# A batch-norm gate chain moved ahead of a block's end, and column sums scaled on ScalarE and turned back

## The chip, the cores and the metric

The kernel runs on one core of a Trainium2 chip. The metric is the device time of one execution in microseconds (us); three executions of the kernel before took 827.94, 829.6 and 832.77 us, median 829.6. The engines are called by their functions: TensorE (PE, its weight loads PEld), VectorE (DVE), ScalarE (ACT), GpSimd (POOL) and SyncE (SP, which issues DMAs).

## The reference

A graph layer on 625 nodes and 20000 edges, 256 features, followed by a mixture of eight experts with two chosen for each node. Cut to what matters:

```python
h = concatenate([x[dst], x[src], edge_attr], axis=1)          # x: layer-normed nodes
gate = sigmoid(bn(silu(h @ W1f + b1f) @ W2f + b2f, g_int, beta_int))   # bn: mean, variance over all edges
msg = gate * (silu(h @ W1m + b1m) @ W2m + b2m)
agg = segment_sum(msg, dst, num_segments=625)
x1 = x + relu(xln + bn(agg, g_bn, beta_bn))                    # bn: mean, variance over the nodes
x2 = x1 + experts(layernorm(x1))                               # 8 experts, top 2, 256 -> 512 -> 256
```

The gate's batch norm needs the mean and the variance of every edge's gate product before the first sigmoid, so the edges are gone through twice; the second batch norm needs all sums before the first expert.

## The kernel before

Matrix products are made of three passes over a high and a low half of each operand (`PASSES`), six matmuls for a 256-deep product of 512 columns.

**The edge pass** takes the edges in 39 groups of 512 and a short group of 32. For a group, TensorE transposes the edge rows into the two banks `p_eaT`, forms the first layer in four banks `p_h1`, adds gathered rows, and forms the gate product in two banks `p_z` (L589). ScalarE applies Silu, splits high halves, copies gates to `zg_st` (L457); VectorE takes low halves, adds the gathered rows and takes the statistics of each group's gates (L498) into `gate_stats`. Gates and hidden values go to DRAM and come back by group, the first four while the pass still runs. At its end ScalarE casts the high halves of the first two groups' hidden values (`hidden_hi`, L350) and copies the short group's gates; GpSimd takes the low halves (`split_hidden`, L355).

**A block's end** stands between the passes: ScalarE, TensorE, VectorE and SyncE each drain and report, GpSimd releases all.

**The message pass** begins with the gate's batch norm: VectorE aggregates the statistics of all forty groups (L741), adds epsilon (L744), ScalarE takes the root (L729, after a table load for the root), VectorE finishes scale and shift in six small operations, ScalarE loads the sigmoid's table and applies it (L704). VectorE clears a zero tile (L757, L759), with which TensorE opens the sum banks (L853). Step g: VectorE forms the message `msgT` (L768) from the value product `p_v` (L822) and the gate; TensorE transposes it into `p_msg` (L833), forms the value product of group g+1, and adds the messages into the sums with one-hot matrices (L845).

**The third stage** transposes the sums (L1209) to take their statistics by feature, computes a scale and a shift by feature, spreads both over the nodes with transposes of a broadcast column (L1220), and has VectorE scale (L1074), shift (L1077), join (L1082) and add the residual (L1086), for tiles 0 to 2 first and for 3 and 4 later. Layer norm, transposes of the nodes (L1232), high halves on ScalarE (L965) and low halves on VectorE (L1069) follow; then the first expert's product in two halves of the nodes (L1251), a sum of both halves on GpSimd (L948), the logits (L1279), and the experts (L1251, L1267).

Every engine's order is written by hand; only semaphores tie them.

## Time and profile before

| | |
|---|---|
| median of three runs | 829.6 us (827.94 to 832.77) |
| profiled execution | 828.19 us, its span 826.4 us |
| PE busy | 780.1 us, 94% |
| DVE busy | 519.1 us, 63% |
| ACT busy | 450.7 us, 55% |
| POOL busy | 448.8 us, 54% |
| mean granted TensorE clock | 0.971 |

The span runs from the first to the last instruction; the execution's own time is 1.8 us longer. A granted clock of 1.00 is 2.4 GHz, 0.50 is 1.2 GHz. The busy shares are means over stages: in the long stretches TensorE is all but always busy, and its idle time gathers at the beginning and in two passages, around 484 us and 684 to 712 us.

### The profile page before, as it was taken

The page shows a single profiled execution, that of the slowest core. Times are in us where ns is not written, and L with a number is a line of the kernel's source. Part 1 is how long each engine was busy: PE and PEld are TensorE (multiplying, and loading weights), DVE is VectorE, ACT ScalarE, POOL GpSimd, SP SyncE. Part 2 cuts the span into 40 slices and gives each one's busy share as a digit, 9 for nine tenths or more (in the row PEclk, how much of TensorE's full clock was granted, in tenths as well). Part 3 has the DMA queues.
Part 4 walks back from the last instruction along what each step waited for, and adds up shares of the span by engine and source line. Part 5 has one row for each costly group of instructions (what it writes and reads, how often), then busy time and mean ns, then how long its engine had stood idle before and what let it go on. Part 6 is the DMA issues. An engine that isn't in the chain of part 4 may idle for free. (4 is left out here: it accounts for less than half of the span.)

```text
span 826.4 us, 14461 instructions
## 1 busy us (share of the span) xinstructions
PE 780.1 (94%) x4531; PEld 674.6 (82%) x4532; DVE 519.1 (63%) x897; ACT 450.7 (55%) x794; POOL 448.8 (54%) x381
## 2 busy tenths in 40 slices
PE   4869999999999999999999989999999994999998
PEld 3658888888888888888888878888888883899998
DVE  3346666566666565666655557778788877656664
ACT  2424555444555555455555467776767671747561
POOL 1377777777777777777777135555444461200000
PEclk9889999999999999999999989999999995999999
DMA  6779999999999999999999956666656642003101
GB/s 178 220 231 327 348 337 334 326 343 336 337 332 339 328 328 334 329 346 331 329 339 332 337 214 223 241 216 211 228 204 221 203 131 102 1 27 102 51 25 32
DMA packets 66430, 201.47 MB, mean 244 GB/s; under 512 B 9826, under 2 KB 17554, under 8 KB 66402
## 3 DMA queue, kind: packets, MB, share of 16 engines
q1 hardware_dynamic: 40266, 118.12, 40.5%
q0 software_dynamic: 25024, 81.94, 29.9%
q10 hardware_dynamic: 1112, 1.06, 0.5%
q8 instruction: 16, 0.26, 0.1%
q14 instruction: 12, 0.10, 0.0%
HBM read 155.93 MB, written 45.14 MB: 243 GB/s over the span
## 5 line engine op out<-in xcount | busy, mean ns | idle before, releaser
L119 POOL DMA_INDIRECT pre<-table_dst,idx x157 | 173.4, 1104 | 49.4 <-issue 47.5
L436 POOL DMA_INDIRECT from_src<-table_src,idx x157 | 156.3, 995 | 53.1 <-issue 47.0
L355 POOL TENSOR_TENSOR hvT_lo<-hv,hvT_hi 128x1024 fp32r<-128x1024 f32 x40 | 99.1, 2478 | 115.4 <-ACT hvT_hi L350 115.4
L567 PE MATMUL p_h<-eaT_hi,w_hi 128*128 128x512 f32 (+1 forms) x320 | 136.4, 426 | 1.5 <-DVE eaT_lo L492 1.5
L516 DVE TENSOR_TENSOR pre<-pre,from_src 128x512 f32<-128x512 f32 (+1 forms) x157 | 99.5, 694 | 50.2 <-DMA from_src<-table_src,idx 50.0
L567 PE MATMUL p_h<-eaT_hi,w_lo 128*128 128x512 f32 (+1 forms) x320 | 126.4, 395 | 0.0
L567 PE MATMUL p_h<-eaT_lo,w_hi 128*128 128x512 f32 (+1 forms) x320 | 126.1, 394 | 0.0
L530 DVE TENSOR_TENSOR h_lo<-h_full,h_hi 128x512 fp32r<-128x512 f32 (+1 forms) x80 | 54.4, 680 | 99.7 <-ACT h_full L471 99.5
L576 PEld LDWEIGHTS p_h<-ident,pre 128*128 128x128 f32 x628 | 79.5, 143 | 29.3 <-DVE pre L516 8.2
L576 PE MATMUL p_h<-ident,pre 128*128 128x128 f32 x628 | 96.3, 277 | 6.9 <-DVE pre L516 6.8
L470 ACT ACTIVATE h_hi<-p_h 128x512 fp32r<-128x512 f32 (+1 forms) x80 | 47.1, 589 | 95.8 <-PE p_h L576 95.8
L478 ACT ACTIVATE hv_st<-p_h 128x512 f32<-128x512 f32 (+1 forms) x80 | 47.1, 591 | 73.7 <-PE p_h L576 73.7
L457 ACT COPY zg_st<-p_z 128x512 f32<-128x512 f32 (+1 forms) x80 | 46.2, 578 | 62.0 <-PE p_z L589 62.0
L498 DVE BATCH_NORM_STATS2 gate_stats<-zg_st 128x512 f32 (+2 forms) x80 | 53.8, 678 | 34.0 <-ACT zg_st L457 33.8
L567 PEld LDWEIGHTS p_h<-eaT_hi,w_lo 128*128 128x128 f32 x320 | 61.0, 191 | 14.4
L768 DVE SCALAR_TENSOR_TENSOR msgT<-p_v,vecs,gate 128x512 f32<-128x512 f32 (+1 forms) x80 | 56.6, 735 | 24.0 <-ACT gate L704 15.1
L567 PEld LDWEIGHTS p_h<-eaT_hi,w_hi 128*128 128x128 f32 x320 | 61.0, 191 | 10.6 <-issue 1.9
L822 PE MATMUL p_v<-hvT_hi,w2v_hi 128*128 128x512 f32 (+1 forms) x160 | 67.0, 418 | 2.2 <-POOL hvT_lo L355 2.2
L567 PEld LDWEIGHTS p_h<-eaT_lo,w_hi 128*128 128x128 f32 x320 | 61.3, 192 | 8.9
L589 PE MATMUL p_z<-h_hi,w2g_hi 128*128 128x512 f32 (+1 forms) x160 | 66.1, 413 | 0.3 <-DVE h_lo L530 0.3
L822 PE MATMUL p_v<-hvT_lo,w2v_hi 128*128 128x512 f32 (+1 forms) x160 | 63.6, 397 | 0.0
L822 PE MATMUL p_v<-hvT_hi,w2v_lo 128*128 128x512 f32 (+1 forms) x160 | 63.4, 396 | 0.0
(211 smaller groups left out, 1684.6 us busy)
## 6 DMA issues: line engine op xcount, KB each, us to landing
h_val<-hv_st SPq DMA_DIRECT2D x40, 512.0 KB, 4.6
z_gate<-zg_st SPq DMA_DIRECT2D x40, 512.0 KB, 7.7
hv<-h_val SPq DMA_DIRECT2D x40, 512.0 KB, 4.4
gate<-z_gate SPq DMA_DIRECT2D x40, 512.0 KB, 3.3
ea<-in_edge_attr_dram SPq DMA_DIRECT2D x39, 512.0 KB, 7.0
raw<-in_L_ffn_W_dram SPq DMA_DIRECT2D x16, 512.0 KB, 4.7
pre<-table_dst,idx POOLq DMA_INDIRECT x157, 6.3
from_src<-table_src,idx POOLq DMA_INDIRECT x157, 6.7
```

The costliest lines, as they stand in the source:

```text
L119: pool.indirect_dma_start(pre[b][0:n, t, :], None, table_dst, bass.IndirectOffsetOnAxis(ap=idx[b][0:n, t:t + 1], axis=0)).then_inc(got_dst ...
L355: nc.gpsimd.tensor_tensor(hvT_hl[b % 2][1][:], hv[b][:], hvT_hl[b % 2][0][:], ALU.subtract).then_inc(hv_lo, 1)
L436: pool.indirect_dma_start(from_src[b][0:n, t, :], None, table_src, bass.IndirectOffsetOnAxis(ap=idx[b][0:n, T + t:T + t + 1], axis=0)).the ...
L470: nc.scalar.activation(h_hl[0][:, k, 0:w], p_h1[k][:, 0:w], ACT.Silu)
L498: nc.vector.bn_stats(gate_stats[:, j, bass.ds(g * 6, 6)], zg_st[par][:, j, 0:w]).then_inc(zg_stats, 1)
L516: nc.vector.tensor_tensor(pre[b][0:n, t, :], pre[b][0:n, t, :], from_src[b][0:n, t, :], ALU.add).then_inc(summed_ok, 1)
L530: nc.vector.tensor_tensor(h_hl[1][:, k, 0:w], h_full[k][:, 0:w], h_hl[0][:, k, 0:w], ALU.subtract).then_inc(h_lo_ok, 1)
L567: nc.tensor.matmul(p_h1[c][:, 0:w], w1_hl[wp][:, k, c * P:(c + 1) * P], eaT_hl[b % 2][dp][:, k, 0:w], start=n == 0, stop=False)
L576: last = nc.tensor.matmul(p_h1[c][:, t * TE:t * TE + n], pre[b][0:n, t, c * P:(c + 1) * P], ident[0:n, 0:n], start=False, stop=t == len(ro ...
L589: last = nc.tensor.matmul(p_z[j][:, 0:w], w2g_hl[wp][:, k, j * P:(j + 1) * P], h_hl[dp][:, k, 0:w], start=n == 0, stop=n == 5)
L768: nc.vector.scalar_tensor_tensor(out=msgT[:, j, 0:w], in0=p_v[j][:, 0:w], scalar=vecs[:, 3, j:j + 1], in1=gate[b][:, j, 0:w], op0=ALU.add, ...
L822: last = nc.tensor.matmul(p_v[j][:, 0:w], w2v_hl[wp][:, k, j * P:(j + 1) * P], hvT_hl[par][dp][:, k, 0:w], start=n == 0, stop=n == 5)
```

## The change

Three edits belong to the first passage, two to the second.

1. `value_layer` (the old `second_layer` of the message pass) is called for group 0 in the edge pass, behind the gate product of the last full group and ahead of the short group. It writes to the transposing banks, now `p_tr`, which are kept over both passes and also serve as `p_msg`. For it, ScalarE's two casts move ahead of the last full group's value Silu.
2. `join_statistics` aggregates the statistics of the first 38 groups, in two halves, ahead of the short group, and writes them back as one slot; the last aggregate reads three slots (18 numbers) in place of forty (240).
3. The gate chain stands at the end of the edge pass, ahead of the block's end, with the loading of both tables; a last activation on a tile `warm2` brings in the sigmoid's. The zero tile stays behind the block's end.
4. ScalarE scales and shifts the transposed sums into `yT`; TensorE turns them back into five banks `p_back`; VectorE's scale and shift steps go.
5. ScalarE takes the first two hidden pieces of expert 0, and the second root, ahead of the last two node tiles' high halves.

```diff
+        def value_layer(pe, p_v, g, par, w=G):
+            pe.wait_ge(hv_lo, g + 1)
+            for j in range(KF):
...
@@ ScalarE, edge pass
+                        if last and b == 2:
+                            for n in range(2):
+                                hidden_hi(act, 0, n)
...
-                    for b in range(2):
-                        hidden_hi(act, 0, b)
                     copy_gates(NG - 1, NQUAD - 1, 3, w=LAST)
+                    nc.scalar.activation(warm[:], warm[:], ACT.Sqrt)
+                    act.wait_ge(chain, 2)
+                    nc.scalar.activation(tmp[:, 0, :], tmp[:, 0, :], ACT.Sqrt).then_inc(std2_ok, 1)
+                    nc.scalar.activation(warm2[:], warm2[:], ACT.Sigmoid)
@@ VectorE, edge pass
+                        if last and b == 2:
+                            join_statistics()
...
+                        for j in range(KF):
+                            for h in range(2):
+                                nc.vector.bn_aggr(part_mv[:, j, h, :], gate_stats[
+                                    :, j, h * half * 6:(h + 1) * half * 6]).then_inc(part_ok, 1)
...
                     gate_statistics(NG - 1, 1, LAST)
+                    dve.wait_ge(vec_ok, 1)
+                    dve.wait_ge(zg_stats, KF * NG)
+                    dve.wait_ge(part_ok, 2 * KF + 3)
+                    for j in range(KF):
+                        last = nc.vector.bn_aggr(mv[:, j, :], gate_stats[:, j, (NF - 2) * 6:NG * 6])
...
@@ TensorE, edge pass
                         second_layer(g, w)
+                        if last and b == 2:
+                            pe.wait_ge(eaT_lo, KF * NG)
+                            value_layer(pe, p_eaT, 0, 0)
@@ TensorE, message pass
-                    second_layer(0, 0)
-
                     pe.wait_ge(zero_ok, 2)
@@ ScalarE, third stage
+                    act.wait_ge(scale_ok, 1)
+                    act.wait_ge(shift_ok, 1)
+                    for lo, up, part, first in ((0, ND, 0, 0), (ND, 4, 0, 0), (4, NT, 1, 4)):
+                        for k in range(KF):
+                            nc.scalar.activation(yT[:, k, lo * TP:up * TP],
+                                                 p_aggT[k][part][:, (lo - first) * TP:(up - first) * TP], ACT.Identity,
+                                                 bias=bn_col[:, 4, k:k + 1],
+                                                 scale=bn_col[:, 2, k:k + 1]).then_inc(yT_ok, 1)
...
+                    hidden(0, 0, first=True, start=True, of=slice(0, 1))
+                    ln_root(1, ND, NT)
+                    hidden(0, 0, first=True, start=True, of=slice(1, 2))
+                    nodes_hi(ND, NT)
+                    hidden(0, 0, first=True, start=True, of=slice(2, NH))
@@ VectorE, third stage
                     def join(t):
-                        dve.wait_ge(scaled, t + 1)
-                        dve.wait_ge(shifted, t + 1)
-                        nc.vector.tensor_tensor(dev[:, t, :], dev[:, t, :], xln[:, t, :], ALU.add).then_inc(joined, 1)
+                        dve.wait_ge(back_psum, t + 1)
+                        nc.vector.tensor_tensor(dev[:, t, :], p_back[t], xln[:, t, :], ALU.add).then_inc(joined, 1)
@@ TensorE, third stage
+                    for t in range(NT):
+                        pe.wait_ge(yT_ok, KF * (1 + (t >= ND) + (t >= 4)))
+                        if t == ND:
+                            pe.wait_ge(b1T_ok, 1)
                         for k in range(KF):
-                            last = nc.tensor.transpose(to[:, k * P:(k + 1) * P],
-                                                       bn_col[:, n, k:k + 1].broadcast_to((P, TP)), ident[:])
+                            last = nc.tensor.transpose(p_back[t][:, k * P:(k + 1) * P],
+                                                       yT[:, k, t * TP:(t + 1) * TP], ident[:])
+                        last.then_inc(back_psum, 1)
```

Where this moves instructions, by the order of the built programs (line numbers of each kernel's own). ScalarE, from the last full group's Silu to the first gate of the message pass, before (`hv_st` is the value Silu, `hvT_hi` the cast, `zg_st` the gate copy; the two branches are the block's end):

```order
L449 CAST eaT_hi<-p_eaT 128x32 x2
L478 ACTIVATE hv_st<-p_h 128x512 x2
L457 COPY zg_st<-p_z 128x512 x2
...
L350 CAST hvT_hi<-hv 128x1024 x2
L457 COPY zg_st<-p_z 128x32 x2
L386 UNCONDITIONAL_BRANCH
L699 UNCONDITIONAL_BRANCH
L727 ACT_TABLE_LOAD
L727 ACTIVATE warm<-warm 125x1
L729 ACTIVATE tmp<-tmp 128x2
L704 ACT_TABLE_LOAD
L704 ACTIVATE gate<-gate,tmp 128x512 x2
```

and now:

```order
L470 CAST eaT_hi<-p_tr 128x32 x2
L352 CAST hvT_hi<-hv 128x1024 x2
L502 ACTIVATE hv_st<-p_h 128x512 x2
...
L478 COPY zg_st<-p_z 128x32 x2
L508 ACT_TABLE_LOAD
L508 ACTIVATE warm<-warm 125x1
L510 ACTIVATE tmp<-tmp 128x2
L511 ACT_TABLE_LOAD
L511 ACTIVATE warm<-warm 125x1
L407 UNCONDITIONAL_BRANCH
L763 UNCONDITIONAL_BRANCH
L768 ACTIVATE gate<-gate,tmp 128x512 x2
```

The casts stand ahead of the last full group's Silu and no longer ahead of the short group's gate copy; both table loads and the root stand ahead of the block's end, and the sigmoid directly behind it.

TensorE, from the last full group's gate product to the first transposes of messages, before (`p_v` the value product; the first and last matmul of each run of twelve or of the short group are shown):

```order
L589 MATMUL p_z<-h_hi,w2g_lo 128x512
L567 MATMUL p_h<-eaT_hi,w_hi 128x32
...
L589 MATMUL p_z<-h_hi,w2g_lo 128x32
L386 UNCONDITIONAL_BRANCH
L811 UNCONDITIONAL_BRANCH
L822 MATMUL p_v<-hvT_hi,w2v_hi 128x512
...
L822 MATMUL p_v<-hvT_hi,w2v_lo 128x512
L853 MATMUL p_agg<-zeros_r 125x512 x3
L833 MATMUL p_msg<-ident,msgT 128x128 x8
```

and now:

```order
L652 MATMUL p_z<-h_hi,w2g_lo 128x512
L386 MATMUL p_tr<-hvT_hi,w2v_hi 128x512
...
L386 MATMUL p_tr<-hvT_hi,w2v_lo 128x512
L630 MATMUL p_h<-eaT_hi,w_hi 128x32
...
L652 MATMUL p_z<-h_hi,w2g_lo 128x32
L407 UNCONDITIONAL_BRANCH
L854 UNCONDITIONAL_BRANCH
L882 MATMUL p_agg<-zeros_r 125x512 x3
L864 MATMUL p_tr<-ident,msgT 128x128 x8
```

Twelve matmuls have moved from behind the block's end to ahead of the short group; behind the block's end TensorE begins with the zero fill.

VectorE in the third stage, from the shift by feature to the first low half of the nodes, before:

```order
L1045 TENSOR_TENSOR bn_col<-vecs,bn_col 128x2
L1074 TENSOR_TENSOR dev<-agg,p_h 125x256 x3
L1077 TENSOR_TENSOR xln<-xln,p_b 125x256 x3
L1082 TENSOR_TENSOR dev<-dev,xln 125x256 x3
L1086 SCALAR_TENSOR_TENSOR x_sb<-dev,x_sb 125x256 x3
L1051 BN_STATS ln_stats<-x_sb 125x6 x3
L1054 BN_AGGR ln_mv<-ln_stats 125x2 x3
L1056 TENSOR_SCALAR ln_std<-ln_mv 125x3
L1074 TENSOR_TENSOR dev<-agg,p_h 125x256 x2
```

and now:

```order
L1093 TENSOR_TENSOR bn_col<-vecs,bn_col 128x2
L1123 TENSOR_TENSOR dev<-p_h,xln 125x256
L1123 TENSOR_TENSOR dev<-p_b,xln 125x256
L1123 TENSOR_TENSOR dev<-p_a,xln 125x256
L1127 SCALAR_TENSOR_TENSOR x_sb<-dev,x_sb 125x256 x3
L1099 BN_STATS ln_stats<-x_sb 125x6 x3
L1102 BN_AGGR ln_mv<-ln_stats 125x2 x3
L1104 TENSOR_SCALAR ln_std<-ln_mv 125x3
L1123 TENSOR_TENSOR dev<-p_y,xln 125x256
```

Three scalings and three shifts are gone ahead of the statistics, and one join stands behind them in place of two scalings; the joins read the banks that TensorE fills from `yT`.

## Rows read from the trace of the kernel before

**Rows 1.** Windows by stage: span; busy PE, PEld, DVE, ACT, POOL; granted clock; DMA.

```profile
486.10:490.90 4.80, 4.80 (x11) 3.80 (x12) 4.05 (x11) 3.42 (x6) 2.89 (x2) 0.50 0.48 174
...
496.00:676.00 180.00, 176.58 (x1077) 154.81 (x1076) 139.74 (x190) 132.82 (x187) 93.06 (x38) 1.00 0.62 215
...
700.10:706.00 5.90, 5.87 (x22) 5.87 (x23) 3.93 (x14) 0.21 (x1) 0.00 (x0) 0.50 0.00 0
...
712.40:823.40 111.00, 110.94 (x851) 109.90 (x851) 66.51 (x138) 63.36 (x138) 0.01 (x1) 1.00 0.13 42
```

**Rows 2.** Timeline, TensorE, end of the edge pass: start, us, line, operation.

```profile
478.47 0.39 PE L589 MATMUL p_z<-h_hi,w2g_lo 128*128 128x512 f32 x1
...
478.70 0.18 PE L567 MATMUL p_h<-eaT_hi,w_hi 128*128 128x32 f32 x1
...
483.63 0.26 PE L589 MATMUL p_z<-h_hi,w2g_lo 128*128 128x32 f32 x1
...
486.10 0.80 PE L822 MATMUL p_v<-hvT_hi,w2v_hi 128*128 128x512 f32 x1 [2.21 <-POOL hvT_lo L355]
...
491.96 1.23 PE L833 MATMUL p_msg<-ident,msgT 128*128 128x128 f32 x8
```

**Rows 3.** Timeline, ScalarE and VectorE, from the last gates to the first message.

```profile
484.46 0.28 ACT L457 COPY zg_st<-p_z 128x32 f32<-128x32 f32 x2
...
485.60 1.28 ACT L727 ACT_TABLE_LOAD   x1 [0.86 <-PEq L386]
...
485.64 2.33 DVE L741 BATCH_NORM_AGGREGATE mv<-gate_stats 128x2 f32<-128x240 f32 x2 [0.67 <-PEq L386]
...
488.43 0.20 ACT L729 ACTIVATE tmp<-tmp 128x2 f32<-128x2 f32 x1 [1.34 <-DVE tmp L744]
...
488.65 1.28 ACT L704 ACT_TABLE_LOAD   x1
...
489.48 0.48 DVE L757 MEMSET zeros<- 125x512 f32 x1
...
489.95 1.52 ACT L704 ACTIVATE gate<-gate,tmp 128x512 f32<-128x512 f32 x2
...
491.06 1.41 DVE L768 SCALAR_TENSOR_TENSOR msgT<-p_v,vecs,gate 128x512 f32<-128x512 f32 x2 [0.64 <-ACT gate L704]
```

**Rows 4.** Groups by form, 686 to 700: busy, mean ns, idle before.

```profile
L1036 DVE BATCH_NORM_AGGREGATE bn_mv<-bn_st 128x2 f32<-128x12 f32 x2 | 0.3, 201 | 0.0
```

**Rows 5.** Timeline, TensorE, two restarts early in the kernel.

```profile
36.87 0.77 PE L567 MATMUL p_h<-eaT_hi,w_hi 128*128 128x512 f32 x1 [1.49 <-DVE eaT_lo L492]
...
40.42 0.40 PE L567 MATMUL p_h<-eaT_hi,w_lo 128*128 128x512 f32 x1
...
49.76 3.67 PE L576 MATMUL p_h<-ident,pre 128*128 128x128 f32 x16 [4.58 <-DVE pre L516]
...
54.22 0.40 PE L589 MATMUL p_z<-h_lo,w2g_hi 128*128 128x512 f32 x1
```

**Rows 6.** Timeline, ScalarE, VectorE and GpSimd around the short group.

```profile
476.12 0.60 ACT L478 ACTIVATE hv_st<-p_h 128x512 f32<-128x512 f32 x1 [1.24 <-PE p_h L576]
...
478.13 0.70 DVE L498 BATCH_NORM_STATS2 gate_stats<-zg_st 128x6 f32<-128x512 f32 x1 [3.53 <-ACT zg_st L457]
...
482.58 1.98 ACT L350 CAST hvT_hi<-hv 128x1024 fp32r<-128x1024 f32 x2
...
483.70 4.67 POOL L355 TENSOR_TENSOR hvT_lo<-hv,hvT_hi 128x1024 fp32r<-128x1024 f32 x2 [24.27 <-ACT hvT_hi L350]
```

**Rows 7.** The chain that ended last, second passage: start, us, what.

```profile
690.14 0.81 PE p_h L1220 x2
...
690.97 1.08 DVE dev L1074 x3
...
696.46 0.65 DVE dev L1074 x2
...
707.97 4.45 POOL xnT L948 x5
```

More of the change, by code:

```diff
@@ L836, in step @@
                         if not (last and b == 3):
-                            second_layer(g + 1, (b + 1) % 2, LAST if last and b == 2 else G)
+                            value_layer(pe, p_v, g + 1, (b + 1) % 2, LAST if last and b == 2 else G)
                         pe.load(flags, active[:, bass.ds(g * NT, NT)])
@@ L1087, in residual @@
                                                        in1=x_sb[:, t, :], op0=ALU.max, op1=ALU.add).then_inc(x1_ok, 1)
-                    dve.wait_ge(st_psum, 1)
-                    for t in range(ND):
-                        scale(t)
-                    dve.wait_ge(st_psum, 2)
-                    for stage in (shift, join, residual):
+                    for stage in (join, residual):
                         for t in range(ND):
```

132 lines of the change are left out of this document (65 added, 67 removed).

## The prediction

> **What bounds the kernel now.** I read four views. First the windows by stage: in the message pass TensorE is busy 176.6 of 180 us, and from the expert logits to the end 110.9 of 111 us [rows 1]. A delay or gain at the start of either stretch therefore moves the end by as much. What can change lies in the two passages between, where TensorE waits; the change touches exactly these. Second, the timeline of TensorE around the end of the edge pass [rows 2]: the last 512-wide gate product is issued at 478.47, the short group of 32 edges runs from 478.70 to 483.89, the first value product only at 486.10, and the first transposes of messages at 491.96. Third, the other engines there [rows 3]: what the transposes wait for is the first message on VectorE at 491.06, and its row names the gate, not the value product, as the last to come. Fourth, the chain that ended last, in the second passage [rows 7]: VectorE's scale, shift, join and residual, then one GpSimd sum of the nodes, 4.45 us, then the logits.
>
> TensorE's clock matters in both. The value product of 486.10 ran at a granted 0.50, 1.2 GHz, until 490.9 and the first expert product at 0.50 until 706.0, 5.9 us after it began [rows 1]. In the early rows [rows 5] work that began at 36.87 is at 2.4 GHz at 40.42 (a 512-column product of 0.40 us in place of 0.77), 3.5 us later; sixteen transposes from 49.76 on have brought the clock up by 54.22, 4.5 us later. So four restarts took 3.5 to 5.9 us.
>
> **The change, first passage.** Times are those of the trace, carried on.
>
> The value product of group 0 goes ahead of the short group. At 2.4 GHz twelve products at 0.23 us (478.47 to 478.70) [rows 2] are 2.8 us. The short group keeps its 5.2 us, so it runs from 481.5 to 486.7 and not from 478.7 to 483.9. What the product leaves behind was not on the path: it ran beside the gate chain, and the message waited for the gate. The move alone gains nothing and starts the end of the chain 2.8 us later.
>
> For that the product must find its operand. ScalarE's two casts (1.98 us together) move to about 473.3, where ScalarE has gaps, 1.24 us before 476.12 among them; one activation slips by a microsecond that nobody waits for. GpSimd has then long been idle (24.3 us before its split); its first split, half of 4.67, is done at about 476.7, 2 us ahead of need [rows 6]. If that cover failed, TensorE would stand for the rest of the split, at most 2.3 us.
>
> The statistics of the first 38 groups are now aggregated ahead of the short group. An aggregate of 240 numbers takes half of 2.33 [rows 3], one of 12 takes 0.20 [rows 4]; in proportion four of 114 are some 2.6 us and three small operations 0.5. VectorE is idle 3.53 us there [rows 6]: nothing, or a few tenths on statistics that are needed much later.
>
> The gate chain, then. Before, the copies of the last gates waited behind the casts and ended at 484.74, 0.85 after the product; now, with the casts gone, 0.25 after it: 486.95. Behind it ScalarE needs two table loads of 1.28, and between and behind them three tiny activations of 0.20 (the square root of 488.43 is one) [rows 3]: 3.2 us, to 490.15. VectorE is quicker up to the root: statistics and two aggregates of 18 numbers at 0.2 [rows 4], ready at 487.8 against 488.45. In the kernel before the first load was hidden beside the long aggregate; there the root waited 1.34 for VectorE [rows 3]. The shorter aggregate makes the load the longer side, so of some 2 us saved on VectorE most is lost.
>
> Then comes the end of the block, where all engines meet; the sigmoid stands behind it. Before, the gate copy ended at 484.74 and the first instruction behind the barrier began at 485.60 [rows 3], 0.86 at most, and statistics and a store issue came between; I take 0.45: 490.6. Behind it VectorE must still clear its zeros and convert them, 489.48 to 490.42, and then spends 0.64 us before the message [rows 3]; in the old order the clearing lay ahead, beside ScalarE's second load. Now 490.6 + 0.95 + 0.64 gives a first message at 492.2; ScalarE's sigmoid half, about 0.8, runs beside it. That is **1.1 us later** than 491.06. Bounds: +0.5 (barrier 0.2, and 0.3 of the 0.64 really the gate's) to +1.5 (barrier 0.86).
>
> The clock. Before, the half clock was spent on the value product, under the gate chain, and full speed was back as the message came. Now TensorE has 32-column work from 481.5 and none from 486.7; its next work is the zero fill of the sums, behind VectorE's zeros, at about 491.6. It starts at 1.2 GHz, as at 486.10. With the 3.5 to 5.9 us of the restarts it reaches 2.4 GHz between 495.1 and 497.5. From the transposes at 493.1 on TensorE bounds the pass, so half of the time until then is lost: 1.0 to 2.2 us. I take the restart at the same place, 4.8 us: **1.7 us lost**.
>
> First passage: +1.1 + 1.7 = **+2.8 us**, between +1.5 and +3.7.
>
> The row of transposes says more. After sixteen of them and nothing else the next products but one take 0.40 us: transposes do bring the clock up here [rows 5]. The Trainium skill, TensorE: Matmul & The Clock Gate, Part 4: PE-mode transpose, says that they do not engage the full clock; this trace disagrees, and the consequence has its place among the rivals.
>
> Each table load costs what its row shows, 1.28: the gate's activation follows the load of 488.65 at 489.95, with 0.02 between [rows 3]. The Trainium skill, ScalarE: Activation LUTs, What ACT_TABLE_LOAD costs, puts a switch at about 2.66 us with its drain; by it both switches would add 2.8 us to the sum, +5.1 in all. The row decides; loads that cost so much (831.2 + 2.8 = 834.0) keep one chance in a hundred, on the slower side.
>
> **The change, second passage.** Before: two transposes spread the scale (0.81 from 690.14), then VectorE runs four steps over three tiles, 0.33 us an operation (690.97, 1.08 for three) [rows 7], twelve operations to 694.97. Now ScalarE scales and shifts the transposed sums, TensorE turns them back, and VectorE keeps two steps of the four. The shift is known two small operations after the scale, about 690.5. ScalarE needs two activations of 375 columns for the first tiles. No row has them; the nearest is the gate's, 512 columns with both operands by column, 1.52 for two, 0.72 each after the overlap [rows 3]. In proportion 0.53, at most 0.72; I take 0.62: 691.75. Two transposes back cost 0.8 like those of 690.14: the first join at 692.55. TensorE delivers a pair about every 0.4, so the third join starts at 693.4 and the residuals end their turn at 694.75 instead of 694.97: 0.2 won. Then one join stands where two scalings (0.65, 696.46) held the reciprocal up [rows 7]: 0.3 won. Together **-0.5 us**; between -0.1 (0.72 per activation and transposes a little slower) and -1.0.
>
> ScalarE's new order (two hidden pieces ahead of the last node copies) lets TensorE resume the first expert product sooner, but the logits wait for GpSimd's sum, from 707.97 to 712.42 [rows 7], which hangs on the last node split, not on ScalarE's pieces. I give it nothing; TensorE will wait longer in front of the logits instead. SP's queue keeps its instructions and their order, and GpSimd has one small memset more at the very start, before any edge.
>
> **Sum.** +2.8 - 0.5 = +2.3 us. The profiled execution took 828.2 (span 826.4 and 1.8 around it): 830.5. The three runs have their median at 829.6, 1.4 above it; the middle of all four is 828.9. I carry the sum to that: **831.2 us**.
>
> **Rivals.** (1) About level, 0 to +1.2. The clock is back after 3.5 us (1.0 lost), the message is late by 0.5, the second passage gives 1.0: +0.5, 829.4. For it: one restart did it in 3.5. Against: the two restarts behind quiet stretches like this one took 4.8 and 5.9. Chance 0.25.
> (2) Slower. The first step of the message pass runs wholly at 1.2 GHz. Its eight transposes take 0.23 (3.67 for 16) instead of 0.15 (1.23 for 8): +0.6; its twelve products 0.43 instead of 0.23, as 486.10 shows beside 478.47: +2.3; its sums, as many columns as four products: +0.8. With the message 1.1 late and 0.5 won: +4.3, 833.2; against the median 829.6 just over half a per cent if the runs lie as high. It decides this way if full speed comes later than some 9 us after the zero fill; the four restarts speak against it, the waits between the products of that step for it. Chance 0.15. The rule of the Trainium skill, TensorE: Matmul & The Clock Gate, Part 4: PE-mode transpose, would bring just this; the row at 49.76 speaks against it.
> (3) Faster by more than 4.1 us. All of the second passage's bound (1.0) with no loss in the first is not a quarter of that; it needs a saving that no row shows. Chance 0.05.
> (4) The move does not happen as written: the split is late and TensorE stands in front of the early product. The message and the clock then cost as above and up to 2.3 more. Chance 0.02.
>
> **How the numbers follow.** Forecast 0.52, level 0.25, slower clock 0.15, faster 0.05, late split 0.02, dear loads 0.01. Half a per cent, 4.1 us, is about what a measurement of this kernel tells from no change. The forecast's own bounds (+0.5 to +3.6) and the level case lie inside it. Within 0.5%: 0.79 (forecast, level and late split); slower 0.16; faster 0.05. Range: low end from the level case on a low run, 828.4; high end from the slower case, 834.0.
>
> **What would show it.** Right: an early value product at 0.23 us apiece; a short group some 2.8 us later; the first message about 13.7 us after the last long gate product is issued (now 12.6, 478.47 to 491.06, and 1.1 more); the second value product of the pass at 0.43 for most of its length; the first join some 1.6 us after the old first scaling, the first expert product 0.5 sooner after the barrier; a longer wait in front of the logits. Wrong: TensorE at full clock when the first messages come, a second value product at 0.23 throughout, a first sigmoid less than 3 us behind the short group's end (forecast 3.9, now 6.1); or gaps in front of the early product.

## The result, and the profile after

The changed kernel took 833.22 us (median of 20 executions, 829.73 to 837.09), the kernel before 830.75 us in 20 executions beside them: a ratio of 1.0031, 95% interval 1.0015 to 1.0046, or 2.5 us slower (1.2 to 3.8). The forecast was +2.3 us. The profiled execution took 835.41 us (span 833.5), 7.2 more than that of before. The table, made from these two profiles, shows that most of this surplus over 2.5 arose outside the two passages.

| stretch of the profile (us) | before | after | difference |
|---|---|---|---|
| start to the issue of the last long gate product | 478.47 | 480.19 | +1.72 |
| from there to the second group's message transposes | 18.32 | 20.96 | +2.64 |
| from there to the first transposes of the sums | 189.21 | 189.39 | +0.18 |
| from there to the first logit product | 26.46 | 26.07 | -0.39 |
| from there to the end of the span | 113.94 | 116.89 | +2.95 |

The second and the fourth row are the change's own work. Of the first, 1.74 us stand already at ScalarE's last long activation of the first layer (474.24 against 472.50), which lies ahead of all that the change moves but GpSimd's small fill at the start; it differs between profiles of one kernel too. The last is two falls of the clock, told of below.

The first passage on TensorE, from its timeline in the profile of the changed kernel (start, duration, engine, line, tiles; the answer to [rows 2]):

```profile
480.19 0.39 PE L652 MATMUL p_z<-h_hi,w2g_lo 128*128 128x512 f32 x1
480.42 0.39 PE L386 MATMUL p_tr<-hvT_hi,w2v_hi 128*128 128x512 f32 x1
...
482.98 0.40 PE L386 MATMUL p_tr<-hvT_hi,w2v_lo 128*128 128x512 f32 x1
483.22 0.18 PE L630 MATMUL p_h<-eaT_hi,w_hi 128*128 128x32 f32 x1
...
487.70 0.26 PE L652 MATMUL p_z<-h_lo,w2g_hi 128*128 128x32 f32 x1
...
488.40 0.37 PE L652 MATMUL p_z<-h_hi,w2g_lo 128*128 128x32 f32 x1
...
493.62 1.65 PE L882 MATMUL p_agg<-zeros_r 125*125 125x512 f32 x3 [4.84 <-DVE zeros_r L802]
...
496.68 0.78 PE L386 MATMUL p_v<-hvT_hi,w2v_hi 128*128 128x512 f32 x1
497.25 0.63 PE L386 MATMUL p_v<-hvT_lo,w2v_hi 128*128 128x512 f32 x1
...
498.35 0.39 PE L386 MATMUL p_v<-hvT_lo,w2v_hi 128*128 128x512 f32 x1
...
501.15 0.60 PE L864 MATMUL p_tr<-ident,msgT 128*128 128x128 f32 x4
```

The twelve early products follow at 0.23 us with no gap, and the short group starts 2.8 us later for them. Its last products take 0.37 instead of 0.26: the clock fell there. Behind the short group TensorE stands for 4.84 us until the zero fill of 493.62. The second value product begins at 0.43 apiece and is at 0.23 from 498.35 on; from the first transposes (495.09) to the second (501.15) TensorE has no gap. The other engines between (ScalarE, VectorE, then GpSimd's split of group 2; the answer to [rows 3]):

```profile
488.81 0.19 ACT L478 COPY zg_st<-p_z 128x32 f32<-128x32 f32 x1 [0.85 <-PE p_z L652]
489.01 1.28 ACT L508 ACT_TABLE_LOAD   x1
490.31 0.20 ACT L508 ACTIVATE warm<-warm 125x1 f32<-125x1 f32 x1
490.42 0.19 ACT L510 ACTIVATE tmp<-tmp 128x2 f32<-128x2 f32 x1
490.62 1.28 ACT L511 ACT_TABLE_LOAD   x1
491.92 0.20 ACT L511 ACTIVATE warm<-warm 125x1 f32<-125x1 f32 x1
492.51 1.52 ACT L768 ACTIVATE gate<-gate,tmp 128x512 f32<-128x512 f32 x2 [0.39 <-PEq L407]
...
492.62 0.48 DVE L800 MEMSET zeros<- 125x512 f32 x1 [1.23 <-PEq L407]
493.14 0.43 DVE L802 CAST zeros_r<-zeros 125x512 fp32r<-125x512 f32 x1
494.19 1.41 DVE L811 SCALAR_TENSOR_TENSOR msgT<-p_tr,vecs,gate 128x512 f32<-128x512 f32 x2 [0.63 <-ACT gate L768]
495.52 2.44 DVE L822 TENSOR_TENSOR onehot<-node_id,idx_num 128x500 fp32r<-128x500 f32 x1
497.87 1.28 DVE L830 TENSOR_TENSOR msg<-p_tr,msg 128x512 fp32r<-128x512 f32 x2
...
495.05 2.37 POOL L357 TENSOR_TENSOR hvT_lo<-hv,hvT_hi 128x1024 fp32r<-128x1024 f32 x1 [1.92 <-ACT hvT_hi L352]
```

The chain from the last gate copy (ends 489.00) to the first message (494.19) is 5.19 us (forecast: 486.95 to 492.2, 5.25): both table loads are in the open, then 0.39 us of meeting at the block's end, then 1.68 us from the sigmoid's start to the message (e4 tells what fills them). One row was not foreseen: the first one-hot (the matrix that sorts messages to nodes) takes 2.44 us where its like takes 0.67.

The second passage (the answer to [rows 7]; TensorE, ScalarE, VectorE and GpSimd):

```profile
695.13 2.60 ACT L995 ACTIVATE yT<-p_h,bn_col 128x375 f32<-128x375 f32 x6 [0.72 <-DVE bn_col L1093]
...
696.40 0.79 PE L1259 MATMUL p_h<-ident,yT 128*125 128x128 f32 x2 [3.29 <-ACT yT L995]
...
697.23 0.42 DVE L1123 TENSOR_TENSOR dev<-p_h,xln 125x256 f32<-125x256 f32 x1 [2.20 <-PE p_h L1259]
...
704.29 0.63 PE L1286 MATMUL p_h<-xnT_hi,w1e_hi 128*128 128x314 f32 x1 [0.91 <-DVE xnT_lo L1117]
...
711.95 4.60 POOL L979 TENSOR_TENSOR xnT<-xnT_hi,xnT_lo 128x250 f32<-128x250 f32 x5 [21.24 <-DVE xnT_lo L1117]
...
716.61 2.35 PE L1314 MATMUL p_b<-wg_sb,xnT 128*125 128x8 f32 x20 [0.99 <-POOL xnT L979]
```

And two windows behind it (columns: the window, its length, busy time and instructions of the five engines, the granted clock, DMA share, GB/s):

```profile
719.00:722.00 3.00, 3.00 (x16) 3.00 (x16) 2.58 (x13) 1.57 (x4) 0.00 (x0) 0.66 0.00 0
...
822.00:825.00 3.00, 3.00 (x18) 3.00 (x18) 1.64 (x5) 0.00 (x0) 0.00 (x0) 0.56 0.00 0
```

TensorE is busy throughout both and yet at 1.2 GHz for part of them. The first fall comes 1.0 us behind the 20 logit products of 8 columns (a wait of 0.99 us stands ahead of these), the second 0.6 us behind ten products whose stationary operand has 8 rows.

### The profile page after: what moved, and what is told of

Read it like the earlier page. It is cut to its first block and busy times, and to the rows that moved or that the text cites. A ratio compares the mean times of both kernels' runs of the same rounds, so it can differ in the third digit from the quotient of the medians.

```text
span 833.5 us, 14479 instructions
## 1 busy us (share of the span) xinstructions
PE 784.4 (94%) x4537; PEld 678.7 (81%) x4538; DVE 517.1 (62%) x894; ACT 453.8 (54%) x801; POOL 449.9 (54%) x382
## 5 line engine op out<-in xcount | busy, mean ns | idle before, releaser
L120 POOL DMA_INDIRECT pre<-table_dst,idx x157 | 176.1, 1121 | 49.5 <-issue 47.5
L386 PE MATMUL p_v<-hvT_hi,w2v_hi 128*128 128x512 f32 (+1 forms) x156 | 65.0, 417 | 0.0
L652 PE MATMUL p_z<-h_hi,w2g_lo 128*128 128x512 f32 (+1 forms) x160 | 62.8, 393 | 0.0
L652 PE MATMUL p_z<-h_lo,w2g_hi 128*128 128x512 f32 (+1 forms) x160 | 62.6, 391 | 0.0
```

What stands on the lines that cost most here:

```text
L120: pool.indirect_dma_start(pre[b][0:n, t, :], None, table_dst, bass.IndirectOffsetOnAxis(ap=idx[b][0:n, t:t + 1], axis=0)).then_inc(got_dst ...
L386: last = nc.tensor.matmul(p_v[j][:, 0:w], w2v_hl[wp][:, k, j * P:(j + 1) * P], hvT_hl[par][dp][:, k, 0:w], start=n == 0, stop=n == 5)
L652: last = nc.tensor.matmul(p_z[j][:, 0:w], w2g_hl[wp][:, k, j * P:(j + 1) * P], h_hl[dp][:, k, 0:w], start=n == 0, stop=n == 5)
```

## The experiments

A single profile is disturbed by where the clock happens to fall, so each run is read in two ways: its time against the kernel before, and the stretches of the table. "Passage 1" is the second row (with the first message's distance from the last long gate product ahead of it), "passage 2" the fourth.

**Each part alone.** e1_first_only keeps the edge pass and the message pass of the changed kernel and puts the old second passage behind them; e2_second_only is the opposite. Their diffs are the two parts of the diff shown ahead, cut at the end of the message pass.

> The changed edge pass and message pass, with the second passage (scale and shift of the sums) as before. My theory: from the issue of the last long gate product to the second group of message transposes 20.9 us (18.32 before, 20.96 with the whole change), the first message about 14 us behind that product, the second value product at .43 apiece for its first half; nothing gained later, so the total is before +2.6 us (about 833.4 where before has 830.75, ratio 1.003). Rival, level: only the later message remains and the clock is back in time, +0 to +1.2 us (ratio 1.000 to 1.0015). Rival, all of the message pass's start at half clock: +4.3 us (ratio 1.005).

> The edge pass and the message pass as before; of the change only the transposed sums that ScalarE scales and TensorE turns back, with the new places of the second root. My theory: from the first transposes of the sums to the first logit product 26.07 us (26.46 before), and nothing else moves: before -0.4 us (ratio 0.9995). Rival: the longer wait in front of the logits (.99 us where .23 stood) and the small products behind it bring TensorE's clock down for 3.4 us there, as the profile of the changed kernel shows at 720.06; then the 0.4 is given back with 1.2 more, before +1.3 us (ratio 1.0015).

e1: 835.23 us, ratio 1.0039 (1.0011 to 1.0067), +3.2 us. First message 15.50, passage 1 22.50. e2: 830.72, ratio 1.0006 (0.9989 to 1.0022): no difference that can be measured. Message 13.91, passage 1 19.61; passage 2 26.11. So the first part costs what the whole change costs, and the second gives nothing that a time shows. The two falls of the clock are in both profiles, so neither half of the change is needed for them; whether one of the halves is, the profiles of the kernel before have to tell. e2, windows:

```profile
716.30:719.60 3.30, 3.30 (x15) 3.30 (x14) 2.61 (x12) 2.28 (x6) 0.00 (x0) 0.50 0.00 0
819.00:822.00 3.00, 3.00 (x16) 3.00 (x15) 0.89 (x3) 0.00 (x0) 0.00 (x0) 0.50 0.06 16
```

**The value product behind the short group** (e3_value_behind):

```diff
-                        if last and b == 2:
-                            pe.wait_ge(eaT_lo, KF * NG)
-                            value_layer(pe, p_eaT, 0, 0)
...
                     groups(pe, step)
+                    value_layer(pe, p_eaT, 0, 0)
```

> The changed kernel, but the first value product stands behind the short group's products instead of ahead of them. My theory: the short group, the gate chain and the end of the block come 2.8 us sooner, the first message 11.2 us behind the last long gate product (14.0 with the change, 12.6 before), TensorE works through the first part of the gate chain; total 830.4 us where the changed kernel has 833.2 (-2.8), and 829.2 if the clock then holds until the messages as well. Rival: the chain behind the short group waits for something that the value product ahead of it does not delay (the last statistics of the long group, GpSimd's split, the flags' load), then the message moves by less than 1.4 us and the total by less than 1.4.

832.47 us, ratio 1.0017 (1.0001 to 1.0033), which overlaps the changed kernel's 1.0031 (1.0015 to 1.0046); message 13.63, passage 1 20.76. The gate chain did come sooner, but the message not by 2.8 us: the clock fell inside the short group, the product ran at 0.43 apiece, and now it was what the block's end waited for. ScalarE has its sigmoid table at 488.92 and stands 2.38 us (TensorE, then ScalarE):

```profile
485.42 0.77 PE L386 MATMUL p_tr<-hvT_hi,w2v_hi 128*128 128x512 f32 x1
...
490.25 0.57 PE L386 MATMUL p_tr<-hvT_hi,w2v_lo 128*128 128x512 f32 x1
...
488.72 0.20 ACT L511 ACTIVATE warm<-warm 125x1 f32<-125x1 f32 x1
491.31 1.52 ACT L766 ACTIVATE gate<-gate,tmp 128x512 f32<-128x512 f32 x2 [2.38 <-PEq L407]
```

**TensorE kept busy through the chain** (e6_busy_chain): 12 products into a free bank behind the short group, 6 more ahead of the zero fill.

```diff
                     groups(pe, step)
+                    for _ in range(12):
+                        nc.tensor.matmul(p_h1[0][:], w2v_hl[0][:, 0, 0:P], ..., start=True, stop=True)
...
+                    for _ in range(6):
+                        nc.tensor.matmul(p_v[0][:], w2v_hl[0][:, 0, 0:P], ..., start=True, stop=True)
                     pe.wait_ge(zero_ok, 2)
```

> The changed kernel with 12 more products of 512 columns behind the short group and 6 in front of the zero fill, into banks that nobody reads, so that TensorE does not stand while ScalarE and VectorE work out the gate's scale; nothing else is moved. My theory (the clock of the first step of the message pass is a term of its own): the granted clock stays at 1.00 through the first message transposes, the second value product runs at .23 apiece from its start, and from the last long gate product to the second message transposes pass 19.7 us instead of 20.96; total 832.0 where the changed kernel has 833.2. Rival: what is late there is the message alone and the step is bound by VectorE's and ScalarE's work on it, so the full clock gives nothing: 20.9 us, 833.2. Rival: the added products delay the end of the block or the zero fill, the first message comes more than .3 us later.

836.99 us, ratio 1.0076 (1.0054 to 1.0098): slower than before by more than the change, though the clock was back. The second value product ran at 0.23 apiece from its start (issued from 492.66 to 495.31). Two things took the gain. The twelve products ended at 488.6 and held the block's end for 1.2 us, as the last rival of the expectation had it (ScalarE was done at 487.54, its sigmoid began at 489.10), so that the first message came at 14.82. And from the message to the second transposes passed 6.33 us, where the kernel before with its full clock has 5.73 and the changed one 6.96; the three steps behind took 5.01, 5.52 and 5.10 us where others take 4.64. VectorE's one-hot against GpSimd's split, and the transposes that open each step:

```profile
491.64 2.39 POOL L357 TENSOR_TENSOR hvT_lo<-hv,hvT_hi 128x1024 fp32r<-128x1024 f32 x1 [1.93 <-ACT hvT_hi L352]
496.87 2.38 POOL L357 TENSOR_TENSOR hvT_lo<-hv,hvT_hi 128x1024 fp32r<-128x1024 f32 x1 [2.84 <-ACT hvT_hi L352]
...
492.11 2.45 DVE L824 TENSOR_TENSOR onehot<-node_id,idx_num 128x500 fp32r<-128x500 f32 x1
497.00 2.79 DVE L824 TENSOR_TENSOR onehot<-node_id,idx_num 128x500 fp32r<-128x500 f32 x1
...
497.12 1.09 PE L866 MATMUL p_tr<-ident,msgT 128*128 128x128 f32 x8
502.13 1.09 PE L866 MATMUL p_tr<-ident,msgT 128*128 128x128 f32 x8
507.65 1.09 PE L866 MATMUL p_tr<-ident,msgT 128*128 128x128 f32 x8
```

The split starts first (491.64, 496.87), the one-hot issued behind it ends when the split has ended (494.56 against 494.03, 499.79 against 499.25). In the kernel before the one-hot of that step starts first, and takes 0.67 (VectorE, then GpSimd):

```profile
492.39 0.67 DVE L779 TENSOR_TENSOR onehot<-node_id,idx_num 128x500 fp32r<-128x500 f32 x1
492.54 2.78 POOL L355 TENSOR_TENSOR hvT_lo<-hv,hvT_hi 128x1024 fp32r<-128x1024 f32 x1 [3.55 <-ACT hvT_hi L350]
```

With the clock back VectorE is next, shut out by GpSimd in the first four steps: the full clock alone gave 0.63 us (6.96 to 6.33), and the steps behind it lost more.

**The one-hot ahead** (e9_ahead_busy): the 12 products behind the short group, without the 6 of e6, and with the one-hot ahead of the message, the zeros filled and the square root called earlier; and, in e10_behind, these edits on e3 in place of the added products.

```diff
+                    one_hot(0, 0)
                     for j in range(KF):
                         message(j, 0, 0, banks=p_eaT)
-                    one_hot(0, 0)
...
+                    nc.scalar.activation(warm[:], warm[:], ACT.Sqrt)
                     copy_gates(NG - 1, NQUAD - 1, 3, w=LAST)
-                    nc.scalar.activation(warm[:], warm[:], ACT.Sqrt)
```

> The changed kernel with four edits: 12 unread products of 512 columns behind the short group; the zeros filled at the start of the edge pass; ScalarE's square root called once ahead of its copies of the short group's gates, so that its table is there when the root comes; VectorE's first one-hot ahead of the first message. Theory A (in the kernel with the 12 and 6 products alone, e6, the clock was back and what was late was VectorE's one-hot behind GpSimd's split, 2.4 to 2.9 us in each of the first four steps): the one-hots take .67, the steps 4.64 us from the second on, the first message comes 12.8 us behind the last long gate product and the second transposes 18.2 us behind it; total 830.5. Theory B (the steps of e6 are slow for another reason): one-hots or steps stay as in e6 (5.2 us), total 834 or more.

> The changed kernel with the first value product behind the short group, the zeros filled at the start of the edge pass, the square root called once ahead of the copies, the first one-hot ahead of the first message; no added products. Theory A (in e3 the block's end waited for the value product, that ran at half clock to 11.5 us behind the last long gate product, and for nothing else): at half clock the first message comes 12.7 us behind the last long gate product and the second transposes 19.5, at full clock 10.4 and 16; in the mean over runs 830.0 us where e3 has 832.5 and the kernel before 830.9. Theory B (the one-hot behind the split is what e3 lost): the message is not sooner than in e3 (13.6), but the one-hot takes .67, total 831.

e9: the one-hots take 0.67 and the steps 4.62, 4.65 and 4.64, which settles the reason for e6's slow steps in its profile, and from the first message to the second transposes pass 5.69 us, as in the kernel before (e10, at full clock there too, has the same 5.69). So 6.96 less 5.69, 1.27 us, come back when the clock and the one-hot are both put right. No run has the half clock with the one-hot ahead, so what the one-hot alone would give is not shown. But the first message came at 15.64, not 12.8, and the time was 835.0, ratio 1.0047 (1.0024 to 1.0071). The twelve products held the block's end again, for 1.4 us (ScalarE's idle time ahead of the sigmoid is 1.83 where 0.39 is usual). And the one-hot needs GpSimd's list of node numbers, written only behind the block's end, and a load of flags into registers that VectorE issues behind it: 1.0 us from the list's end (491.88) to the one-hot.

```profile
491.21 0.67 POOL L752 IOTA node_id<- 128x625 f32 x1 [12.28 <-POOLq L410]
...
492.88 0.68 DVE L825 TENSOR_TENSOR onehot<-node_id,idx_num 128x500 fp32r<-128x500 f32 x1 [4.18 <-POOL node_id L752]
```

Put ahead of the message, the one-hot made it wait for both. e10: 832.71, ratio 1.0021 (0.9999 to 1.0043), no better than e3: its message came at 14.40, behind the same list and flags. What the executions of e6 and e9 lose beyond their profiled ones (831.9 against a median of 837.0, 833.7 against 835.0) no profile shows; it stays open.

**The zeros filled at the start** (e4_zeros_early): the memset and the cast move from behind the block's end to the head of VectorE's edge pass.

> The changed kernel with the two tiles of zeros filled by VectorE at the start of the edge pass instead of behind its end, in memory of their own; nothing else is moved. Theory A (behind the end of the block VectorE's own fill and cast, .95 us, stand ahead of the first message; GpSimd's split of group 2 shuts VectorE's one-hot out when it starts first): the first message comes .85 us sooner behind the sigmoid, the one-hot starts before the split and takes .67 instead of 2.44 us. Theory B (the message waits for the gate alone): it moves by less than .2, and the one-hot stays at 2.4. Either way TensorE is at half clock there, so that the second message transposes come at most .9 sooner.

It was run once, 837.07 us, so only its profile is read: the first message stands 1.61 us behind the sigmoid's start, 1.68 in the changed kernel, and the one-hot still takes 2.50. Filling the zeros on VectorE is not what the message waits for; but theory B's gate alone is not it either, for in the kernel before the message stands 1.11 us behind the sigmoid's start. GpSimd's list, then VectorE's message:

```profile
493.83 0.66 POOL L750 IOTA node_id<- 128x625 f32 x1 [12.83 <-POOLq L410]
...
495.49 1.41 DVE L812 SCALAR_TENSOR_TENSOR msgT<-p_tr,vecs,gate 128x512 f32<-128x512 f32 x2 [2.74 <-ACT gate L772]
```

In the program VectorE waits for that list and loads its flags ahead of the message. From the list's end to the message pass 1.00 us here, 1.07 in the changed kernel, and 1.0 to the one-hot that stands there in e9 and e10; in the kernel before the list ended 2.06 us ahead of the message. So my step that put 0.95 us for the zeros in the open chose the wrong row; the list and the flags take about the same time.

**The falls of the clock behind the logits.** e7_busy_logits adds five unread products in the wait ahead of them; e11_logits_spread, whose central edit follows, issues the products of each node tile behind the 7th, 9th, 11th, 14th and 17th product of the next expert; and the kernel before was profiled twice more.

```diff
-                    pe.wait_ge(xnT_ok, NT)
-                    for t in range(NT):
-                        for k in range(KF):
-                            last = nc.tensor.matmul(p_log[:, t, :], ...)
-                    last.then_inc(log_psum, 1)
-                    first_product(0, 1)
+                    first_product(0, 1, between=logits)
```

> The changed kernel with 5 more products of 512 columns in front of the logit products, into a bank that nobody reads, in the wait for GpSimd's sum (.99 us). Theory (the wait and the 20 products of 8 columns behind it bring the clock down for 3.4 us in most executions of either kernel, and the profile of before is one of the few without it): no stretch at half clock between the logits and the last products, the stretch from the first logit product to the end takes 115.2 us instead of 116.9, total 831.5 where the changed kernel has 833.2. Rival: the 20 products of 8 columns alone bring it down, nothing changes, and the added products cost up to .2: 833.3.

> The changed kernel with the logit products of the five node tiles spread among the second expert's first products (behind the 7th, 9th, 11th, 14th and 17th) instead of one behind the other ahead of them; nothing added or left out. Theory (the wait of .99 us and the 2.35 us of 8-column products bring the clock down for 3.4 us there in most executions of either kernel, and a second fall 98.99 us after the clock is back comes with it, before the last products): TensorE does not wait there and stays at full clock to the end in most executions; from the first product behind the wait to the end 3 to 4 us less, total 830.0 where the changed kernel has 833.2 (ratio to before 0.999). Rival: the clock falls all the same, gain only the wait: 832.3 (1.002). Rival: the routing, which starts 1.6 us later on VectorE, delays the first weighted sum and with it the second products: 834.

> The kernel before once more, for a second profile. Theory (the first profile is one of the few without a fall of the clock behind the logits and before the last products): from the first logit product to the end 116.9 us instead of 113.94, with 3.4 us at half clock in each of the two places; the second message transposes 18.3 to 19.6 us behind the last long gate product; from the first transposes of the sums to the first logit product 26.0 to 26.5. Rival: 113.9 again, and the 116.9 of the other kernels is the change's.

> The kernel before a third time, for a profile alone. Theory (whether the clock falls behind the logits depends on where in the clock's steps an execution happens to stand, in either kernel; before's executions with a mean clock of .967 have the falls, those with .971 and more do not): about one chance in two that this one shows them, and then from the first logit product to the end 116.9 us instead of 113.9 and a time of 831 to 834 us; without them a time of 828 to 830 us. Rival (before never has them): 113.9 at any time, also over 831 us.

From the first logit product to the end: 113.84 in e7, 114.15 in e11; 113.90 and 113.93 in the two new profiles of before, 113.94 in its first; 116.9 to 117.0 in e1, e2, e3, e4, e6, e9 and e10. Three profiles of before are without the falls, so the "one of few" of my expectation is wrong; all have a mean clock of 0.971. A window of before's second profile:

```profile
716.00:719.00 3.00, 3.00 (x23) 3.00 (x22) 2.59 (x14) 2.83 (x8) 0.00 (x0) 1.00 0.01 3
```

In the profiles that have the first fall the logits began 6.7 to 7.1 us behind the return of the full clock in the expert products, in the three of before and in e7 6.4 to 6.5: e7's added products may have done nothing. e7's time: 833.72, 1.0017 (1.0000 to 1.0035); e11's: 832.35, 1.0014 (0.9995 to 1.0033), both overlapping the changed kernel's. e11 has no fall although its logits began 6.9 behind the return; that speaks for the spreading, on one profile. e12, told of next, spreads them too (they begin 8.3 behind the return) and is without the first fall, but has the second (at 1.2 GHz from 816.9 to 820.3): the second does not need the first.

Whether the change makes the falls more frequent is not settled. Of 74 executions of before timed beside these runs 33 have a mean clock of 0.968 or less (median 832.5 us) and 30 one of 0.971 or more (829.5); of the changed kernel's 20 it is 14 (834.3) and 4 (830.8). Both falls together are 6.8 us at 1.2 GHz, which is 0.004 of the mean clock, the step between the two sorts. If the lower sort are the executions with falls, they cost some 3.0 us in 45% of before's and 70% of the changed kernel's, 0.75 us of the difference. This is an estimate on a weak sign: no profile of before shows a fall, and in other kernels the mean clock does not tell (e6's profile has both falls at 0.973, e7's none at 0.967).

**The chain and the product back behind the block's end** (e12_chain_behind): of the first part only the early casts, splits and joined statistics are kept, the second part whole; the value product and the chain stand in the message pass again, with the square root's table called ahead of the copies, the zeros filled early, and the logits spread as in e11.

```diff
-                        if last and b == 2:
-                            pe.wait_ge(eaT_lo, KF * NG)
-                            value_layer(pe, p_eaT, 0, 0)
...
+                    value_layer(pe, p_eaT, 0, 0)
                     pe.wait_ge(zero_ok, 2)
```

> What the first passage can be without the value product ahead of the short group. From the changed kernel: the value product first in the message pass, as before, the chain to the gate's scale there too, as before; kept are the statistics joined early and the early split of the hidden values; the zeros filled at the start of the edge pass, the square root called once ahead of the copies; the logits spread as in e11. Theory (the 2.8 us that the short group waits and TensorE's idle time until the messages are what the change pays): the value product starts 6.5 us behind the last long gate product (7.6 before), the second message transposes come at 17.0 (18.3 to 19.6 before, 21.0 to 22.5 with the change); total 4 to 5 us below the changed kernel with the logits' part: 826.5 to 828 (ratio to before 0.996). Rival: the first step stays bound by the half clock and by VectorE, second transposes at 18.5, total 829.

829.23 us, ratio to before 0.9968 (0.9949 to 0.9988), 2.6 us faster than before in the mean (1.0 to 4.2), and faster than the changed kernel. Passage 1 took 18.77, not 17.0: the short group ran at half clock, the value product began 8.49 us behind the gate product instead of 6.5, and at 0.43 apiece it, not the gate, was what the second half of the message waited for (TensorE, then VectorE):

```profile
488.03 0.77 PE L389 MATMUL p_tr<-hvT_hi,w2v_hi 128*128 128x512 f32 x1 [1.12 <-PEq L410]
...
491.27 0.75 DVE L807 SCALAR_TENSOR_TENSOR msgT<-p_tr,vecs,gate 128x512 f32<-128x512 f32 x1 [1.54 <-ACT gate L746]
493.19 0.75 DVE L807 SCALAR_TENSOR_TENSOR msgT<-p_tr,vecs,gate 128x512 f32<-128x512 f32 x1 [1.18 <-PE p_tr L389]
```

Against the changed kernel passage 1 is 3.0 us shorter (18.77 against 21.74, the mean below). Against the kernel before it is not shorter at all (18.77 against 18.87), and from the first transposes of the sums to the end the two profiles take 140.6 and 140.4 us. So what makes e12 faster than before no profile shows; 8 of its 12 executions have a mean clock of 0.971 or more, where before has 30 of 74. How much each edit gives was not tried apart.

## Why the prediction was right, step by step

**The first passage, +2.8.** Four profiles have the old one (three of before, e2), four the new one as written (the changed kernel, e1, e7, e11). The first message comes 12.59, 12.59, 13.56 and 13.91 us behind the last long gate product in the old, 14.00, 15.50, 14.89 and 14.02 in the new: means of 13.16 and 14.60, **+1.44** where the forecast had +1.1. Passage 1 as a whole: 18.32, 18.29, 19.27, 19.61 against 20.96, 22.50, 22.52, 20.97: means of 18.87 and 21.74, **+2.87**. The rest, **+1.43**, stands where the forecast had +1.7 for the clock. The sum holds, both terms lie within their bounds, and the four "right" signs that belong here are in the rows: 0.23 us for each early product, a short group 2.8 later, a first message at 14.0 (13.7 was named), a second value product at 0.43 until 498.1. The sigmoid is 3.7 us behind the short group's end (3.9 forecast).

What was mis-sized is one assumption under the message: that the short group keeps its 5.2 us. It took 5.55 in the profile of the changed kernel and 7.05 in e1, because the clock falls inside it, and that happens in profiles of either kernel (0.37 instead of 0.26 a product in e2's second half too). With each profile's surplus over 5.19 taken off, the message stands 13.64 or 13.65 us behind the gate product in all four new profiles, 1.05 more than the 12.59 of the two old ones without a fall: that is the forecast's +1.1. The two old ones with a fall hide part of it (a short group 1.6 and 1.9 longer, a message 1.0 and 1.3 later); the rest of the +1.44 is the clock inside the short group. But part of it is luck. The forecast came from the zeros' 0.95 us and 0.64 behind them, 1.59; e4 shows that the message waits for GpSimd's list and the flags, which the prediction does not have, and these took 1.68.

**The clock as a term of its own** stands, with a condition that I had not seen. In the changed kernel TensorE bounds this step, as forecast, and is at half clock until 498.1. But from the message to the second transposes the full clock alone gave back 0.63 us (e6), since VectorE's one-hot was shut out behind the split there; the full clock and the one-hot ahead gave 1.27 (e9). In the changed kernel the two delays run side by side: the converted message ends at 499.2 on VectorE, the value product at half clock at 500.2. The prediction has no such second delay; about half of what it put down to the clock would have stayed without it.

**The second passage, -0.5.** This is the term whose size failed. Its steps came as told: the first join 1.72 us behind the old first scaling (1.6 named), 0.61 an activation (0.62 taken), one join in place of two scalings, and the first expert product 13.75 us behind the first transposes of the sums in all ten profiles that have the new order, 14.13 in all four that have the old: -0.38. But at the logits only -0.27 is left in the means (26.37 for the four, 26.10 for the seven new ones whose logits are as the change has them), inside the bounds of -0.1 to -1.0, and -0.14 between two profiles whose full clock returned at about the same distance behind those transposes, 19.0 and 18.8 us (e1 26.04, e6 25.90). What took the rest: GpSimd's sum takes 4.60 where the four old ones have 4.44 to 4.46. That it is slower because VectorE works on the hidden pieces beside it without a pause is not shown. TensorE waits longer in front of the logits, as said: 0.99 us where 0.23 stood. e2's time, +0.5 us (-0.9 to +1.8), is in keeping with so little.

**The rivals.** Level (0 to +1.2) is excluded by the interval only just, and by the traces plainly: the clock's return took 4.5 us behind the zero fill, not 3.5. The slower case needed the whole first step at 1.2 GHz; the clock was back in the middle of its value product. Faster is excluded by the interval. Early split and TensorE's wait for it: no gap ahead of 480.42. Dear table loads: the next activation stands 0.02 us behind each load of 1.28. The Trainium skill, TensorE: Matmul & The Clock Gate, Part 4: PE-mode transpose, says that transposes do not engage the full clock. Here the clock came back behind the zero fill's three products, eight transposes and part of a value product together, so this passage does not decide on it; the sixteen transposes cited in the prediction speak against it.

**The base.** Carrying the sum to the middle of four times gave 831.2; the later medians of before, 830.75 to 831.95, show that this middle, 828.9, stood 2 to 3 us low. The difference was right, the level was not.

## What to carry to other kernels

Moving matrix work ahead of a short last piece is no gift when it was running under the chain that the piece feeds: the product that was free is then paid in full in front of the chain, and TensorE stands idle behind it and restarts at half clock. Before filling such a hole ask what is second: here VectorE's one-hot, which waits for all of GpSimd's split if the split starts first, was nearly as late as TensorE at half clock. And read more than one profile before a stretch is put down to a change; the same code gave 18.3 to 19.6 us and 21.0 to 22.5 for the same passage.

## What the runs showed of the hardware

Some operations of VectorE that are issued while GpSimd subtracts wait for GpSimd's end, however small they are. In the changed kernel, GpSimd's two splits and VectorE beside them:

```profile
476.03 4.96 POOL L357 TENSOR_TENSOR hvT_lo<-hv,hvT_hi 128x1024 fp32r<-128x1024 f32 x2 [14.76 <-ACT hvT_hi L352]
...
476.28 2.23 DVE L577 BATCH_NORM_AGGREGATE part_mv<-gate_stats 128x2 f32<-128x114 f32 x4
478.63 2.39 DVE L583 TENSOR_SCALAR gate_stats<-part_mv 128x4 f32<-128x4 f32 x1
```

The scaling of 128x4 numbers took 2.39 us, until the second split had ended; the one-hot took 2.4 to 2.9 in place of 0.67, and 0.67 again where it starts first. Others were not held up: the four aggregates ran through beside the first split (0.56 apiece), and the messages of 494.19, which read a bank of the value product, took 1.41 though a split began at 495.05, as in the kernel before. The Trainium skill, SBUF — State Buffer, SBUF: two separate sides, says that the two engines share a pair of ports, which only some operations of VectorE need and which the one that starts first holds for its whole instruction; these rows agree.

In the changed kernel the granted clock fell twice while TensorE was busy: at 720.0 behind 2.35 us of 8-column logits, and at 822.4 behind the biases' 2.4 us of products with 8 rows, each time for 3.4 us. The last stretch took 116.9 us with both falls and 113.9 without them, some 3.0 us less. The same products ran at the full clock in three profiles of the kernel before, so what else has to be there for a fall is open.
